# Loads reordered around a stage boundary, steps of the first group split by term, and more output buffers for ScalarE

## The edit

In the last places of group 11 the keys and queries of head 4 are issued right after the values of head 2, ahead of the stores of the last C21 and C12 blocks; the four pieces of x (acc, 512 KB each) leave that place and are issued in the loop, one at head 0, one at head 1, two at head 2. In group 0 the steps P2 to P3 run over all four places term by term: first all products of high halves, then, after the wait for the weights' remainder, all with that, then, after the wait for the tokens' remainder, the rest; DVE makes its four C11 sums of that group together, ahead of the remainders of P5. ACT writes its C21 blocks into four buffers, where it had two. The steps left out below (P7, P4, P3) are changed as P6 is.

```diff
@@ -133,7 +132,7 @@
             kept_p1 = [s1(f"kept_p1_{t}", [P, BANK]) for t in range(PLACES)]
             kept_u2 = [s1(f"kept_u2_{t}", [P, BANK]) for t in range(PLACES)]
             dve_out = [s1(f"dve_out{i}", [P, BANK]) for i in range(DVE_RING)]
-            act_out = [s1(f"act_out{i}", [P, BANK]) for i in range(ACT_RING)]
+            act_out = [s1(f"act_out{i}", [P, BANK]) for i in range(PLACES)]
 
 
         with ExitStack() as second:
@@ -340,9 +339,8 @@
                 store_dve(g, 0, 1, t, 2)
 
             def store_c21(g, t):
-                i = t % ACT_RING
                 sp.wait_ge(c21_made, placed(g, t))
-                sp.dma_start(stored_block(g, 1, 0, t), act_out[i][:, :]).then_inc(act_stored[i], 16)
+                sp.dma_start(stored_block(g, 1, 0, t), act_out[t][:, :]).then_inc(act_stored[t], 16)
 
             def load_x_tile(n):
 
@@ -382,8 +380,10 @@
 
             def wait_stored(g):
 
-                for s in dve_stored + act_stored:
+                for s in dve_stored:
                     sp.wait_ge(s, 32 * (g + 1))
+                for s in act_stored:
+                    sp.wait_ge(s, 16 * (g + 1))
 
             def load_acc(i):
 
@@ -437,9 +437,7 @@
                         load_bias(3)
                         load_kq(3)
                         load_v(2)
-                        load_acc(0)
-                        load_acc(2)
-                        load_acc(1)
+                        load_kq(4)
                     if g == 0:
                         reload_w(1, A22)
                     for t in places:
@@ -462,6 +460,11 @@
                     load_piece(next_piece)
                     next_piece += 1
                 if h == 0:
+                    load_acc(0)
+                if h == 1:
+                    load_acc(1)
+                if h == 2:
+                    load_acc(2)
                     load_acc(3)
                 if h + 4 < H:
                     load_bias(h + 4)
@@ -469,7 +472,7 @@
                     wait_stored(GROUPS - 1)
                     sp.dma_start(ag[:, :, :], w_ag.rearrange("p (c n) -> p c n", c=C)).then_inc(ag_loaded, 16)
                     sp.dma_start(b_base_sb[:, :], b_base.partition_broadcast(P)).then_inc(base_bias_loaded, 16)
-                if h + 4 < H:
+                if 0 < h and h + 4 < H:
                     load_kq(h + 4)
 
             for t in range(B):
@@ -687,12 +690,10 @@
                 act.activation(kept_p1[t][:, :], chain[t][:, :], ACT.Copy, scale=-1.0).then_inc(u3_kept, 1)
 
             def make_c21(g, t):
-                i = t % ACT_RING
                 act.wait_ge(products, prod(g, S_P4, t))
-                uses = (PLACES * g + t) // ACT_RING
-                if uses > 0:
-                    act.wait_ge(act_stored[i], 16 * uses)
-                act.activation(act_out[i][:, :], chain[t][:, :], ACT.Copy, scale=-1.0).then_inc(c21_made, 1)
+                if g > 0:
+                    act.wait_ge(act_stored[t], 16 * g)
+                act.activation(act_out[t][:, :], chain[t][:, :], ACT.Copy, scale=-1.0).then_inc(c21_made, 1)
 
             def copy_x(b):
                 act.wait_ge(x_turned, b + 1)
@@ -1015,15 +1018,13 @@
             dve.wait_ge(w_loaded[A22], 16)
             sum_w(S_P5, w_sum, w_raw[A21], w_raw[A22])
             token_sum(0, 0)
-            make_c11(0, 0)
-            make_c11(0, 1)
+            for t in range(PLACES):
+                make_c11(0, t)
             make_w_lo(0, S_P5)
             make_t_lo(0, S_P5)
             dve.wait_ge(w_lo_made[S_P5], 1)
             sum_w(S_P6, w_sum, w_raw[A11], w_sum)
             token_sum(0, 1)
-            make_c11(0, 2)
-            make_c11(0, 3)
             make_w_lo(0, S_P6)
             make_t_lo(0, S_P6)
             dve.wait_ge(w_summed[S_P5], 1)
@@ -1302,6 +1303,26 @@
                         if c == 1:
                             ins.then_inc(products, 1)
 
+            def first_group(i, banks, start, free):
+
+
+                both = [[operands(0, i, t, c) for c in range(2)] for t in range(PLACES)]
+                pe.wait_ge(w_hi_made[i], 1)
+                pe.wait_ge(t_hi_made[i], 1)
+                for t in range(PLACES):
+                    free(t)
+                    for c, ((th, _), (wh, _)) in enumerate(both[t]):
+                        pe.matmul(banks[t][:, :], th, wh, start=start and c == 0, stop=False, skip_group_check=True)
+                pe.wait_ge(w_lo_made[i], 1)
+                for t in range(PLACES):
+                    for (th, _), (_, wl) in both[t]:
+                        pe.matmul(banks[t][:, :], th, wl, start=False, stop=False, skip_group_check=True)
+                pe.wait_ge(t_lo_made[i], 1)
+                for t in range(PLACES):
+                    for c, ((_, tl), (wh, _)) in enumerate(both[t]):
+                        ins = pe.matmul(banks[t][:, :], tl, wh, start=False, stop=c == 1, skip_group_check=True)
+                    ins.then_inc(products, 1)
+
             def product(g, i, t, to, start):
                 for c in range(2):
                     ins = three(to, *operands(g, i, t, c), start=start and c == 0, stop=c == 1)
@@ -1318,9 +1339,8 @@
 
             def forms_made(g, i):
                 pe.wait_ge(w_lo_made[i], g + 1)
-                if (g == 0 and i != S_P1) or g == X_FIRST:
-                    n = 0 if g == 0 else 1
-                    pe.wait_ge(t_lo_made[i], n + 1 if i != S_P1 else n)
+                if g == X_FIRST:
+                    pe.wait_ge(t_lo_made[i], 2 if i != S_P1 else 1)
 
             def do_p1(g, places):
                 if g == 0:
@@ -1335,39 +1355,56 @@
                         turn_x(2 * (g - V_GROUPS) + 1)
 
             def do_p2(g, places):
+                if g == 0:
+                    first_group(S_P2, extra, True, lambda t: None)
+                    return
                 forms_made(g, S_P2)
                 for t in places:
-                    if g > 0:
-                        pe.wait_ge(c12_made, placed(g - 1, t))
+                    pe.wait_ge(c12_made, placed(g - 1, t))
                     if t >= 2 and V_GROUPS <= g < X_FIRST:
                         pe.wait_ge(x_copied, 2 * (g - V_GROUPS) + t - 1)
                     product(g, S_P2, t, extra[t][:, :], True)
 
             def do_p5(g, places):
+                if g == 0:
+                    first_group(S_P5, extra, True, lambda t: pe.wait_ge(c11_made, placed(0, t)))
+                    return
                 forms_made(g, S_P5)
                 for t in places:
                     pe.wait_ge(c11_made, placed(g, t))
                     product(g, S_P5, t, extra[t][:, :], True)
 
             def do_p6(g, places):
+                if g == 0:
+                    first_group(S_P6, chain, False, lambda t: pe.wait_ge(p1_kept, placed(0, t)))
+                    return
                 forms_made(g, S_P6)
                 for t in places:
                     pe.wait_ge(p1_kept, placed(g, t))
                     product(g, S_P6, t, chain[t][:, :], False)
 
...
```

More of the change, by code:

```diff
@@ L45 @@
 DVE_RING = 6
-ACT_RING = 2
 TURNS = (2, 2, 4, 4, 4, 4, 4, 4, 2, 2)
@@ L199, in program @@
         dve_stored = [sem(f"dve_stored{i}") for i in range(DVE_RING)]
-        act_stored = [sem(f"act_stored{i}") for i in range(ACT_RING)]
+        act_stored = [sem(f"act_stored{i}") for i in range(PLACES)]
         x_loaded = [sem(f"x_loaded{i}") for i in range(3)]
@@ L818, in _ @@
                 if h == H // 2:
-                    for s in dve_stored + act_stored:
+                    for s in dve_stored:
                         act.wait_ge(s, 32 * GROUPS)
+                    for s in act_stored:
+                        act.wait_ge(s, 16 * GROUPS)
                 for n in pieces_at(h):
@@ L1358, in do_p7 @@
             def do_p7(g, places):
+                if g == 0:
+                    first_group(S_P7, chain, False, lambda t: pe.wait_ge(u2_kept, placed(0, t)))
+                    return
                 forms_made(g, S_P7)
@@ L1364, in do_p4 @@
             def do_p4(g, places):
+                if g == 0:
+                    first_group(S_P4, chain, False, lambda t: pe.wait_ge(u3_kept, placed(0, t)))
+                    return
                 forms_made(g, S_P4)
@@ L1370, in do_p3 @@
             def do_p3(g, places):
+                if g == 0:
+                    first_group(S_P3, extra, False, lambda t: pe.wait_ge(c22_made, placed(0, t)))
+                    return
                 forms_made(g, S_P3)
```

## The program it belongs to

```python
def _L0_xattn_ref(hidden_states, key_value_states, attention_mask, position_bias, ln_weight, w_q, w_k, w_v, w_out):
    x = _rmsnorm(hidden_states, ln_weight)
    h_q = (x @ w_q.T).reshape(b, lq, H, DH)
    h_k = (key_value_states @ w_k.T).reshape(b, lk, H, DH)
    h_v = (key_value_states @ w_v.T).reshape(b, lk, H, DH)
    score = jnp.einsum('bqhd,bkhd->bhqk', h_q, h_k) + position_bias[None]
    score = jax.nn.softmax(jnp.where(m, score, -jnp.inf), axis=-1)
    score = jnp.where(m, score, 0.0)
    attn = jnp.einsum('bhqk,bkhd->bqhd', score, h_v).reshape(b, lq, H * DH)
    return hidden_states + attn @ w_out.T
...
x = x + jnp.tanh(g_xattn[0]) * _L0_xattn_ref(_layernorm(x, axis=-1), ctx_4096, ...)
x = x + jnp.tanh(g_ffn[0]) * _L0_ffn_ref(_layernorm(x, axis=-1), ...)
```

## Baseline

| what | value |
|---|---|
| time, median of 3 runs (lowest to highest) | 850.97 us (850.04 to 851.58) |
| the profiled execution's own time | 851.46 us |
| its span | 849.7 us |
| PE busy | 831.7 us (98%) |
| DVE, ACT, POOL busy | 454.9, 427.2, 419.7 us |
| PE's share of the chain that ended last | 89% |
| DMA | 149.62 MB, mean 176 GB/s |

### Its profile

One profiled execution on the slowest core, in us unless ns is written; L12 is line 12 of the kernel. 1 busy time (PEld: TensorE's weight loads), 2 busy tenths in 40 slices (PEclk: granted clock), 3 DMA queues, 4 the chain that ended last, 5 costly groups with the idle time before them and its releaser, 6 DMA issues.

```text
span 849.7 us, 12541 instructions
## 1 busy us (share of the span) xinstructions
PE 831.7 (98%) x4338; PEld 702.4 (83%) x4338; DVE 454.9 (54%) x786; ACT 427.2 (50%) x1043; POOL 419.7 (49%) x301
## 2 busy tenths in 40 slices
PE   8999999999999999999999889999999999999997
PEld 6788888888888888888888778888888888888876
DVE  6965553424433594434334656765565556454674
ACT  5654443535445464434433746766656555644332
POOL 0186537162533536261612546665555555652465
PEclk9999999999999999999999979999999999999999
DMA  6455864636363535626257787756556555631001
GB/s 222 150 197 160 302 204 149 226 122 214 137 222 134 189 114 190 218 105 225 90 200 261 257 266 249 241 193 203 181 187 200 193 181 185 216 120 38 2 37 63
DMA packets 93183, 149.62 MB, mean 176 GB/s; under 512 B 7360, under 2 KB 44352, under 8 KB 93120
## 3 DMA queue, kind: packets, MB, share of 16 engines
q1 hardware_dynamic: 93120, 148.81, 51.8%
HBM read 96.36 MB, written 52.43 MB: 175 GB/s over the span
## 4 chain that ended last, share of the span: by engine, by line
PE 89%; DVE 4%; DMA 2%; ACT 2%; issue 1%; POOL 1%; SPq 0%; POOLq 0%; ACTq 0%
PE chain L1272 10%; PE chain L1274 10%; PE chain L1273 10%; PE extra L1272 8%; PE extra L1274 8%; PE extra L1273 8%; PE extra L1424 6%; PE extra L1430 6%; PE extra L1427 6%; PE chain L1385 6%; PE chain L1410 6%; PE extra L1397 3%; DMA qT<-q_scr 1%; ACT probs L760 1%; DMA t_raw<-in_ctx 1%
## 5 line engine op out<-in xcount | busy, mean ns | idle before, releaser
L523 POOL TENSOR_TENSOR w_lo<-w_raw,w_hi 128x1024 fp32r<-128x1024 f32 x33 | 81.9, 2481 | 199.1 <-ACT w_hi L649 199.1
L760 ACT ACTIVATE probs<-probs,neg_max 128x128 f32<-128x128 f32 x256 | 99.3, 390 | 42.7 <-DVE neg_max L1097 42.7
L1424 PE MATMUL extra<-wo_hi,attn_hi 128*128 128x512 f32 x240 | 105.1, 438 | 0.2 <-DVE acc L1127 0.2
L551 POOL TENSOR_TENSOR full_bias<-mask_bias,pos_bias 128x1024 f32<-128x1024 f32 x32 | 76.4, 2388 | 54.4 <-DVE probs L1090 36.8
L559 POOL TENSOR_TENSOR probs<-probs,prob_scale 128x512 f32<-128x512 f32 x64 | 66.7, 1042 | 72.0 <-DVE prob_scale L1106 71.6
L1430 PE MATMUL extra<-wo_hi,attn_lo 128*128 128x512 f32 x240 | 101.8, 424 | 0.0
L1427 PE MATMUL extra<-wo_lo,attn_hi 128*128 128x512 f32 x240 | 101.5, 423 | 0.0
L1272 PE MATMUL chain<-t_hi,w_hi 128*128 128x512 f32 x256 | 100.0, 391 | 0.0
L1274 PE MATMUL chain<-t_hi,w_lo 128*128 128x512 f32 x256 | 99.6, 389 | 0.0
L1273 PE MATMUL chain<-t_lo,w_hi 128*128 128x512 f32 x256 | 99.6, 389 | 0.0
L649 ACT ACTIVATE w_hi<-w_raw 128x1024 fp32r<-128x1024 f32 x59 | 62.2, 1055 | 68.9 <-PE extra L1274 56.5
(11 more groups left out here) (161 smaller groups left out, 1847.0 us busy)
## 6 DMA issues: line engine op xcount, KB each, us to landing
kT<-k_scr SPq DMA_DIRECT2D x32, 512.0 KB, 3.8
qT<-q_scr SPq DMA_DIRECT2D x32, 512.0 KB, 4.8
v<-v_scr SPq DMA_DIRECT2D x32, 512.0 KB, 4.4
v_scr<-dve_out SPq DMA_DIRECT2D x48, 256.0 KB, 4.2
k_scr<-dve_out SPq DMA_DIRECT2D x48, 256.0 KB, 2.1
q_scr<-dve_out SPq DMA_DIRECT2D x48, 256.0 KB, 2.0
w_raw<-in_w_k SPq DMA_DIRECT2D x16, 512.0 KB, 4.7
w_raw<-in_w_q SPq DMA_DIRECT2D x16, 512.0 KB, 4.5
```

The lines of the kernel that those rows point to most:

```text
L523: pool.tensor_tensor(w_lo[i][:, :], w_from[i][:, :], w_hi[i][:, :].bitcast(F32), ALU.subtract).then_inc(w_lo_made[i], 1)
L551: pool.tensor_tensor(full_bias[:, :, :], mask_bias[:, :, :], pos_bias[p][:, :].unsqueeze(1).broadcast_to([P, B, P]), ALU.add).then_inc(bia ...
L760: ins = act.activation(probs[p][:, b, :], probs[p][:, b, :], ACT.Exp, bias=neg_max[:, p, b:b + 1], scale=1.0, accum_out=sums[:, p, b:b + 1])
L1424: pe.matmul(bank, ah[:, at], wh, start=first, stop=False, skip_group_check=True)
```

## Forecast, written ahead of the run

The prediction took TensorE to set the time nearly everywhere. From 850.97 us it took 6.4 for wait and clock at head 4, 1.6 for the first group and 0 for ACT's places: 843.0 us, range 839.8 to 846.8.

## Timing with the edit

The edit saved 0.66% of the run time.

The kernel takes 845.35 us (median of 6 runs, 843.82 to 845.95) where the kernel before takes 850.84 us (6 runs, among them the 3 of the time before): ratio 0.9934, 95% interval 0.9921 to 0.9948, so 5.5 us (0.65%) are gone. The span of the profiled execution falls from 849.7 to 843.9 us. The two fastest of the six runs (843.82 and 843.86 us) had a mean granted clock of 0.997 and 0.998 and the other four 0.995 or 0.996, so the profiled execution (845.67 us, 0.995) is one in which the clock cost more than in those two.

A forecast was written before the change was run, and what follows sets the result against it.

The forecast's parts named there:

- The wait for head 4's queries: Before head 4's scores: TensorE's 7.84 us wait goes, the load landing near 482, before TensorE asks at 484.8.
- A new wait behind it: Before the third output tile: TensorE waits 3.4 us, its bank held up through head 4's late position bias.
- The clock behind the new wait: Around the new wait: a possible clock fall takes up to 2 us off the 7 us net gain.
- wait and clock: Around head 4's scores: together 10.5 us before the change; 7 us net expected back, 6.4 us in the sum.
- The first group: Group 0: high-half products no longer wait for the last remainder; most of 2.6 us idle goes, net 1.6 us.
- ScalarE's four places: ACT's C21 blocks: four places instead of two free no TensorE wait, 0 us.
- The way to slower that was named: Output sums: x's pieces late, two waits with fallen clock cost 12.4 us against 10.5 won: 852.9 us; slower 0.02.

## Looking back

### Why the prediction was right, and which term was too small

**The main cause.** The gain of 5.5 us is mostly that of the queue's order at the boundary of the two stages. There the DMA engines are full (365 to 375 GB/s in the kernel after) and SyncE's one queue moves what was issued in turn, so a load's place in the queue sets when it lands. The loads' order alone brings 3.7 us (847.31 against 850.98 us; 2.6 to 5.6 by the interval). Of that order, the keys and queries of head 4 put ahead bring nothing by themselves (850.40 against 851.15 us, ratio 0.9992): TensorE then waits 7.39 us for the first output sum, whose chain hangs on head 4's position bias, where it had waited 7.84 us for the queries. Only with x's pieces, 2 MB in all, behind as well does the bias come early enough to leave 3.89 us (2.85 in the profile of the loads' order alone).

**The wait for head 4's queries, forecast to go: right.** They were to be asked for some 6 us earlier; they were, at 474.05 where it had been 481.46, and TensorE did not wait for them.

**A new wait behind it, forecast at 3.4 us through the bias, GpSimd, VectorE in order and the first output sum: right, 3.89 us, by that very chain.** The bias was the cause: with that one 64 KB load moved ahead the wait is 1.19 us, a second of 1.52 us follows, and the kernel takes 842.26 us.

**The clock behind the new wait, forecast as "up to 2 us", with 0.6 in the sum: this is the term that was mis-sized.** It fell to 0.50, the lower of the two levels (1.2 GHz of 2.4), at the wait's end and stayed there until about 498. Two output tiles took 6.55 us; with products in the wait that add to no result they took 3.77 us at 1.00, and the kernel took 842.30 us. So the fall cost 2.8 us, about as much as before the change: there the products from 492.58 to 499.74 took 7.16 us that took 4.65 us after it, 2.5 us more (the forecast had 2.7). A wait of half the length won nothing at all on the clock. The Trainium skill, in "TensorE: Matmul & The Clock Gate", section "HAM oscillation — how this bites in real kernels", tells of a kernel whose waits for DMA throw the clock to half, so that the products after each wait start slow; the trace agrees, with 0.50 behind waits of 7.84 and 3.89 us, and 1.00 where the wait was filled, though only the first of the two waits was ended by a DMA and the other by VectorE's sum.

Put together, by rows: wait and clock were 7.84 + 2.5 = 10.3 us before and are 3.89 + 2.8 = 6.7 us after, so 3.6 us were won there; the forecast had 6.4. Of the 2.8 us that are missing, 2.2 are the clock's (2.8 for 0.6) and 0.5 the wait's (3.89 for 3.4). The same stretch taken whole, from the second half of head 1's attention to that of head 2's, took 20.64 us (483.69 to 504.33) and takes 17.14 (481.50 to 498.64), 3.5 us less.

**The first group, forecast at 1.6 us net: right for the idle time; what it adds to the gain is known only roughly.** Its products of high halves no longer wait for the last remainder. TensorE's idle time there fell from 2.58 to 1.03 us, by 1.55; of what is left, 0.40 us is a wait for VectorE, which was expected to give a part back, and 0.63 us has no cause that the profile shows. The scores of head 2 start 2.2 us earlier; the rest is no more than profiles differ by, for the kernel with the loads' order alone started them 0.8 us earlier too. How much of it stays is decided by the waits behind it. Alone, in front of the unchanged wait for the queries, the first group brought 1.1 us (ratio 0.9985, 0.9974 to 0.9997), and in one profiled run nothing: TensorE came 1.7 us earlier and waited 10.15 us where it had waited 7.84. In front of the new wait most of it went the same way, as far as two profiles can tell: with the loads' order alone the scores of head 2 start at 472.17 and the third output tile at 492.46, with the whole change at 470.75 and 492.09, so that 0.4 of 1.4 us are left. By the medians, 3.7 and 1.1 make 4.8 us and the change brings 5.5; the 0.7 between lies within these intervals.

**ScalarE's four places, forecast at 0: nothing speaks against it, and nothing shows it.** They took 27.7 us of waiting from ScalarE, but TensorE had waited only 0.2 us for it. No run had the places alone, so a part of the 0.7 us could be theirs.

**The range** of 839.8 to 846.8 us held the 845.35. The forecast was 843.0, 2.35 us too low. The clock and the wait together make 2.7; that the total came out a little nearer is luck: the scores of head 2 started 2.2 us earlier and not 1.6, and without the first group's part they differed by as much (0.8 us).

**The way to slower that was named**, x's pieces coming too late for the output sums, did not come: the one long wait ended with the first sum, and that sum had waited for VectorE's order and the bias. (The 852.9 us that the forecast gave for this way also left out the 1.6 us of the first group.)

### What to carry to other kernels

Where one full queue feeds several engines, sort the loads by when the critical engine needs what hangs on them, and follow each small load through all engines that take their work in order: 64 KB of bias, which reached TensorE only through GpSimd and VectorE, cost 3.1 us by its place in the queue (845.35 us, and 842.26 with it issued ahead). Before a load is pulled ahead, look for the wait that ends next; a gain is worth no more than the distance to it, and a gain made in front of a wait that the queue ends can be given back there.

A wait of TensorE is to be priced with the slower products behind it: here 2.8 us on top of 3.9. Where it can't be removed, products that go nowhere, into a free bank, took that second part away here (842.30 us).

### What the runs showed of the hardware that was not expected

The cost of the fallen clock grew with the wait only in part of these runs: it was nothing behind 1.19 us, 1.6 us behind 2.85, and the same 2.8 us behind 3.89 as behind 7.39. The same two output tiles, each time behind the wait for the first output sum, took:

| kernel | wait, us | two output tiles, us |
|---|---|---|
| the change, wait filled with products | none | 3.77 |
| the change, head 4's bias issued ahead | 1.19 | 3.79 |
| the loads' order alone | 2.85 | 5.37 |
| the change | 3.89 | 6.55 |
| head 4's keys and queries ahead alone | 7.39 | 6.56 |

Each line is one profiled execution. Behind 2.85 us the clock fell only after TensorE was at work again: granted were 0.90 from 492 to 494, 0.50 from 494 to 496 and 0.74 from 496 to 498, the wait having ended at 492.46. With the bias ahead a second wait of 1.52 us came some 6 us behind the first, and the clock stayed at 1.00 through both.

A small load takes as long as what is ahead of it: the position biases of the kernel after, 64 KB each, landed in 1.8 us at best and 9.5 us at worst, with a median of 3.9. The Trainium skill says, in "DMA: Bandwidth & Descriptors", section "Queues, rings and completion order", that each DMA engine consumes the descriptors of one queue in the order of its ring, though completion as a whole need not keep that order. The trace agrees with the first half: 1.05 MB more ahead of head 4's bias, in the kernel before, moved GpSimd's sum that waited for it from 489.98 to 492.35.
